# A gather-bound graph network kernel: the numbers 0 to 127 of the one-hots are read from PSUM in place of SBUF

### What is the reference?

```python
def gcn_conv(x, W, b, src, dst, n_nodes):
    ...
    norm = dinv[s] * dinv[d]
    xw = x @ W
    msg = xw[s] * norm[:, None]
    out = jax.ops.segment_sum(msg, d, num_segments=n_nodes)
    return out + b
...
out = gcn_conv(x, W1, b1, src, dst, N_NODES)
out = jax.nn.relu(batch_norm(out, gamma1, beta1))
out = gcn_conv(out, W2, b2, src, dst, N_NODES)
```

### What was edited?

A piece of PSUM bank 7, 128 float32 numbers a partition, takes the place of `iota_bf` as the first operand of the one-hot. At the start of each layer VectorE waits until the bank's earlier readers are done (in layer 1 `v_kept`, in layer 2 ScalarE's copies of rows, `y_copied[1]`), copies `iota_bf` there and waits for that copy. At the end of each layer TensorE waits for all 210 one-hots before linear part 26 overwrites bank 7.

```diff
         deg_sums = ps[0:LOW, TABLE_BANKS, 0:NHI + HWIN]
         psflat = ps[:, :, :].rearrange("p b c -> p (b c)")
+        iota_ps = ps[:, 7, 0:WIN]
...
                 def make_onehot(g, u):
                     shape = [P, CPG, WIN]
-                    dve.tensor_tensor(onehot[:, u, :, :], iota_bf[:, 0:WIN].unsqueeze(1).to_broadcast(shape),
+                    dve.tensor_tensor(onehot[:, u, :, :], iota_ps.unsqueeze(1).to_broadcast(shape),
                                       relT[:, bass.ds(g * CPG, CPG)].unsqueeze(2).to_broadcast(shape),
                                       ALU.is_equal).then_inc(oh_fast, 1)
...
                 with dve.If(bad == 0):
+                    if run == L1:
+                        dve.wait_ge(v_kept, NCH)
+                    else:
+                        dve.wait_ge(y_copied[1], NCH // 2)
+                    step(dve.tensor_copy(iota_ps, iota_bf[:, 0:WIN]))
                     for u in range(2):
                         make_onehot(u, u)
                     strides(dve, fours, stride_end)
...
                 with pe.If(bad == 0):
                     strides(pe, fours, lin_finish, stride_middle)
 
+                    pe.wait_ge(oh_fast, (NG + 2) * (run + 1))
                     pe.wait_ge(ev_fast, NEAR_END + run * NG)
                     lin_part(STRIDES, 0, last_banks(STRIDES))
                     turn_two(NG // 2 - 1, (NG // 2 - 1) % 2)
```

### What did one profiled run look like?

One profiled execution on the slowest core, in us unless ns is written; L12 is line 12 of the kernel. 1 busy time (PEld: TensorE's weight loads), 2 busy tenths in 40 slices (PEclk: granted clock), 3 DMA queues, 4 the chain that ended last, 5 costly groups with the idle time before them and its releaser, 6 DMA issues.

```text
span 6087.3 us, 54331 instructions
## 1 busy us (share of the span) xinstructions
PE 3342.8 (55%) x14189; PEld 2561.8 (42%) x14190; DVE 1651.6 (27%) x3727; ACT 919.7 (15%) x2020; POOL 3537.9 (58%) x3625
## 2 busy tenths in 40 slices
PE   4545554354545455544444454454555445659998
PEld 4433333233433333333333333333333333548887
DVE  8311111111111111141111111111111114657777
ACT  5100000000000000030000000000000002545556
POOL 0467666666766666726676666676676663331111
PEclk5677777676777667777777776777777767779999
DMA  3633333333333333353333333333333333341111
GB/s 111 195 94 94 93 93 93 94 93 92 95 96 93 93 92 94 94 171 92 94 95 93 94 92 93 94 93 94 97 95 93 91 93 81 90 128 50 49 49 42
DMA packets 264811, 573.75 MB, mean 94 GB/s; under 512 B 67247, under 2 KB 141970, under 8 KB 264466
## 3 DMA queue, kind: packets, MB, share of 16 engines
q0 software_dynamic: 170496, 464.56, 26.2%
q1 hardware_dynamic: 93074, 105.92, 5.9%
q10 hardware_dynamic: 1152, 2.20, 0.1%
HBM read 514.17 MB, written 58.26 MB: 94 GB/s over the span
## 4 chain that ended last, share of the span: by engine, by line
POOL 30%; another core or an unknown queue 22%; issue 21%; PE 19%; DVE 3%; ACT 2%; DMA 2%; DVEq 1%; SPq 0%; POOLq 0%; ACTq 0%
POOL spare L692 30%; PE ps L2013 7%; PE ps L1805 5%; PE ps L2028 3%; PE ps L1705 1%; PE ps L1931 1%; PE ps L1733 1%; DVE spare L1213 1%; DVEq L1226 1%; PE ps L1827 1%; DMA spare<-messages,idx_stage 1%; DMA rows_mem<-in_x_dram 1%; ACT acc L873 1%; ACT spare L905 0%
## 5 line engine op out<-in xcount | busy, mean ns | idle before, releaser
L692 POOL DMA_INDIRECT spare<-messages,idx_stage x3328 | 3308.9, 994 | 1656.0 <-issue 1166.6
L1805 PE MATMUL ps<-spare 128*128 128x256 f32 x6656 | 2055.5, 466 | 1693.9 <-issue 644.3
L1805 PEld LDWEIGHTS ps<-spare 128*128 128x128 f32 x6656 | 1529.4, 237 | 2178.3 <-issue 1162.3
L1213 DVE TENSOR_TENSOR spare<-iota_bf,tables 128x1024 f32<-128x1024 bf16 x420 | 508.6, 1223 | 1435.8 <-remote 1056.6
L1230 DVE TENSOR_TENSOR acc<-acc,ps 128x256 f32 x416 | 175.6, 422 | 2637.8 <-remote 1852.6
L824 ACT ACTIVATE win_rows<-ps 128x512 f32<-128x512 f32 x208 | 124.2, 597 | 4637.2 <-remote 3494.8
L1705 PE MATMUL ps<-ident,win_rows 128*128 128x128 f32 x832 | 159.3, 325 | 594.1 <-ACT win_rows L824 363.7
L2013 PE MATMUL ps<-acc 128*128 128x256 f32 (+1 forms) x2048 | 416.7, 355 | 4.2 <-issue 3.2
L750 POOL DMA_INDIRECT out_dram<-acc x112 | 113.0, 1009 | 524.9 <-DVE acc L1655 393.0
L1705 PEld LDWEIGHTS ps<-ident,win_rows 128*128 128x128 f32 x832 | 121.3, 169 | 643.4 <-issue 630.1
L2013 PEld LDWEIGHTS ps<-acc 128*128 128x128 f32 x2048 | 351.2, 191 | 47.6 <-issue 5.7
(11 more groups left out here) (287 smaller groups left out, 2011.7 us busy)
## 6 DMA issues: line engine op xcount, KB each, us to landing
spare<-messages,idx_stage POOLq DMA_INDIRECT x3328
rows_mem<-in_x_dram SPq DMA_DIRECT2D x54, 448.0 KB, 3.9
acc<-routed_rows SPq DMA_DIRECT2D x48, 268.0 KB, 2.9
spare<-dinv_row SPq DMA_DIRECT2D x56, 224.0 KB, 4.2
messages<-spare SPq DMA_DIRECT2D x23, 448.0 KB, 5.7
spare<-in_x_dram SPq DMA_DIRECT2D x22, 448.0 KB, 4.3
messages<-ring SPq DMA_DIRECT2D x19, 448.0 KB, 4.0
messages<-rows_mem SPq DMA_DIRECT2D x14, 448.0 KB, 4.0
```

The lines of the kernel that those rows point to most:

```text
L692: pool.indirect_dma_start(out=slots[:, c % SLOTS, :], out_offset=None, in_=t_dram[layer], in_offset=bass.IndirectOffsetOnAxis(ap=idx_stage ...
L1213: dve.tensor_tensor(onehot[:, u, :, :], iota_bf[:, 0:WIN].unsqueeze(1).to_broadcast(shape), relT[:, bass.ds(g * CPG, CPG)].unsqueeze(2).to ...
L1805: last = pe.matmul(ps[0:WIN, q // 2, u * D:(u + 1) * D], onehot[:, u, j, 0:WIN], slots[:, q * CPG + j, :], start=j == 0, stop=j == CPG - 1)
```

### How long did it take before?

| | us |
|---|---|
| median of 3 runs | 5516.95 |
| the profiled execution, first to last instruction (its span) | 6087.3 |
| layer 1, from the first gather to the last | 214 to 2610 |
| layer 2, from the first gather to the last | 2703 to 5095 |
| routing and experts | 5095 to 6087 |

### What was predicted before the run?

GpSimd's gather pace, 1.252 us a gather, was taken to bound the kernel. From the median, 5516.95 - 167 (gathers freed) + 3.3 (layer ends) = 5353 us, 3.0% less; range 5241 to 5470.

### What happened to the run time?

The edit saved 2.3% of the run time.

| | median, us | lowest to highest | runs |
|---|---|---|---|
| before | 5510.62 | 5499.77 to 5518.88 | 4 |
| after | 5383.28 | 5381.69 to 5385.16 | 4 |

The ratio is 0.9769, with a 95% interval of 0.9756 to 0.9781: 127 us less.

A forecast was written before the change was run, and what follows sets the result against it.

The forecast's parts named there:

- Step 1: Gather stretches: gathers no longer stand until a one-hot with two SBUF inputs ends; 167 us less.
- the scaling: 150.6 us of lengthened gathers, divided by 1 - 0.098 for GpSimd's pauses, gives 167 us for the unprofiled run.
- The upper bound: Most the freed gathers could gain: half the one-hots cost 0.98 us, half 0.36; 279 us.
- The lower bound: Least the freed gathers could gain, if the unprofiled run needed the same 1299.3 us outside the gathers: 51 us.
- Step 2: The one-hot on VectorE with its PSUM operand: 1.22 to 1.24 us, 1.22 taken; the difference is covered.
- Step 3: Layer start: the copy to PSUM and its waits cost nothing, between 0 and 1 us.
- Step 4: Layer end: TensorE's wait for all one-hots delays the last turn 1.67 us, 3.3 us for two layers; twice at half clock.
- Hidden by the ring: GpSimd's waits for ring slots take what the gathers gain: 5520 us wholly hidden, some 5437 half hidden; 9%.
- The gather not freed: One SBUF operand still holds the gather, or its lengthening has another cause: 5520 us; 3%.
- Denser gathers stretching the pauses: Signals come late while gathers run densely, so GpSimd's waits get longer: 5658 us at two pitches more each; 4%.

The follow-up runs named there:

- Second profile of before: The kernel before, nothing edited, profiled once more: span 5507.1 us; measured 5514.81 us, ratio 0.9997.
- first profile: The kernel before, unchanged, in the profiled execution that the prediction read: 6087.3 us.
- the fill in the change: The changed kernel with a memset of 768 unread numbers a partition ahead of each one-hot: 5387.23 us, ratio 0.9784.

### Why the prediction came out so

**The balance.** Second profile of before to profile after, 5507.1 to 5383.4 us, is -123.7: the gathers' busy time 3276.6 to 3147.0, -129.6, all of it out of the two gather stretches; the ends of the layers, from 11.58 + 11.56 to 14.41 + 12.93, +4.2; between the layers, from 71.14 to 72.01, +0.9; after the last addition +0.8.

**Step 1, the lock goes: right in kind, too large.** 167 us were forecast for 128 to 130. The term that failed is the scaling. It took the pauses of the first profile as time in which one-hots cost nothing, and put 0.40 us on each one-hot of a run without them. The first profile itself shows otherwise. Of its one-hots 38 start within a pause, and 37 of these lengthened the gather that ended the pause, by 0.47 us in the mean; the gather of the earlier trace rows is one:

```profile
1033.29 1.22 DVE L1213 TENSOR_TENSOR spare<-iota_bf,tables 128x1024 f32<-128x1024 bf16 x1 [11.73 <-remote]
...
1033.88 1.48 POOL L692 DMA_INDIRECT spare<-messages,idx_stage  x1 [6.50 <-remote]
```

So the pauses diluted nothing, and there was nothing to scale up. Unscaled, 150.6 us would still have been too much: the second profile has 128.3 / 416 = 0.31 us a one-hot for the first's 0.36, as its one-hots fall at other moments of the gathers' pitch. There the one-hots made after an odd group mostly start 4.9 to 5.1 (72 of 208) or 6.2 to 6.9 us (111) after that group's last gather starts. Four pitches are 5.00 us, so that 57 of those 72 start just after a gather and cost under 0.05 us. The one-hots after odd groups cost 54.5 / 208 = 0.26 us each, those after even groups 74.9 / 208 = 0.36. With starts spread evenly it would be 1.09 x 1.09 / 2 / 1.251 = 0.475 us each, 198 us in all. The upper bound rested on half of the one-hots costing 0.98: the two of the earlier trace rows were near the worst there is, not a usual case. The lower bound, 51, carried over the 1299.3 us outside the gathers; in the second profile that is 5507.1 - 2145.8 - 2143.9 = 1217.4. With it the same sum gives 5516.95 - 1217.4 - 4166.7 = 132.9 us, close to what came.

That it is the place of the operand is shown: waits and copy alone change nothing, float32 in SBUF neither, and twice the work with PSUM costs nothing where in SBUF it costs 64 us. The Trainium skill states both halves (SBUF — State Buffer, Who interferes with whom): a VectorE instruction with two SBUF inputs contends with a GpSimd instruction that reads SBUF, one with at most one SBUF input, outside the modes that use two ports, doesn't. The runs agree, 985 to 991 ns a gather against 946. Its report that tensor_tensor did not hold up DMAs doesn't hold for these gathers; their row numbers lie in SBUF, but that it is the reading of those that is held was not tried.

**Step 2** held: 1220 ns for the new one-hot, 1223 before.

**Step 3** held within its bounds. The copy is the first row here, and the one long gather starts 0.65 us into the first of the two one-hots behind it (timeline of after):

```profile
214.62 0.29 DVE L1293 CAST ps<-iota_bf 128x128 f32<-128x128 bf16 x1 [6.22 <-DMA messages<-spare]
...
215.59 1.30 POOL L693 DMA_INDIRECT spare<-messages,idx_stage  x1 [85.93 <-issue]
```

The one-hot has no part in its length. It is the first gather of the program, and it takes 1.30 us in every kernel with the row in PSUM, also where it starts 0.16 us ahead of the one-hot (the fill in the change). In the second profile of before it took 1.42, as it starts 0.97 us into a one-hot and 1.30 + 1.09 - 0.97 = 1.42. So of the lengthening by one-hots nothing remained. Why the first gather is longer is open; that of layer 2 isn't.

**Step 4** held in order, and in size between its two figures: 4.2 us for 3.3, or 6.6 at half clock, 2.83 of them in layer 1 and 1.37 in layer 2. Counted from the last gather, the wait put off the start of the linear part by 2.02 and 1.64 us. Most of the rest is the length of that part, which went with TensorE's granted clock: from 2.42 us to 3.15 in layer 1, as the clock was 0.62 and then 0.50, its lower level of 1.2 GHz, and from 2.24 to 1.61 in layer 2, at 0.67 and then 1.00, which is 2.4 GHz (the windows of the two linear parts, first in the second profile of before, then in the profile after):

```profile
2368.05:2370.47 2.42, 2.42 (x5) 1.14 (x4) 1.23 (x1) 1.71 (x3) 0.00 (x0) 0.62 0.00 0
4593.90:4596.14 2.24, 2.24 (x5) 0.99 (x4) 1.23 (x1) 1.71 (x3) 0.00 (x0) 0.67 0.00 0
...
2304.57:2307.72 3.15, 3.15 (x5) 1.40 (x6) 0.00 (x0) 0.44 (x1) 0.00 (x0) 0.50 0.00 0
4469.77:4471.38 1.61, 1.61 (x5) 0.82 (x6) 0.00 (x0) 0.44 (x1) 0.00 (x0) 1.00 0.00 0
```

Ahead of either part of the kernel after, TensorE had mostly waited for the last gathers to land: it was busy in 2.60 of the 6 us from 2296.0 on, at 0.64, and in 2.83 of the 6 us from 4461.5 on, at 0.78. Why the clock was up in one and not in the other stays open.

**The rivals.** Hidden by the ring: the pauses occur in no later profile, so there was nothing to hide in; the argument that the median leaves no room for them was right. The gather not freed: false, 946 ns. Denser gathers stretching the pauses: no pauses, and the stretch is 1664 pitches of 1.250 us. Forecast were 163.7 us less, and 127.3 came, 36 apart, nearly all of it step 1; as the median of before fell by 6 with the new runs, the time stands 30 us over the forecast, inside its range.

### What carries over to other kernels?

Where GpSimd's indirect gathers set the pace, look for VectorE instructions with both inputs in SBUF that run beside them, and move one input to PSUM: here it freed the gathers without making VectorE slower. Price such a hold from a whole ordinary execution, by the gathers' busy time over the median one, and not from the clearest pair in the timeline; and before scaling a figure out of a profile that is longer than the timed runs, take a second profile, and look in the rows whether the scaled time was as free as supposed.

### What did the runs show that was not expected?

The price of a held gather depends on a few tenths of a microsecond: the same one-hots cost 128 us in all, or 214 when they start 0.74 us later, so that an edit on VectorE that does nothing but shift them can move the time by 84 us. A one-hot that stands ready behind a fill held gathers before it ran: up to 2.73 us for one gather, 305 us for a fill of 0.70 us ahead of each. Behind a comparison or an addition it didn't, and why the fill is different no run here shows.
